# Attention and spiking feed-forward block on one core: q and v read from SBUF copies instead of PSUM

### Which function is being tuned?

```python
x = L0_attn_x                                    # [4, 1024, 128] float32
x = x + _layernorm(attn(_layernorm(x)))          # 16 heads of 8
x = x + _layernorm(ffn(_layernorm(x)))

# attn: position i keeps the scores of j = i and j = i - 1, i - 2, i - 4, ..., i - 512
raw = jnp.einsum('blhd,bmhd->bhlm', q, k)        # q, k, v = x @ W.T + b
scores = jnp.where(mask, raw, 0.0) / scale       # all others count as a score of 0
out = einsum('bhlm,bmhd->blhd', softmax(scores), v) @ Wo.T + bo

# ffn: five steps of a spiking neuron on y
h = jnp.square(jax.nn.relu(x @ W_fc.T));  y = h @ W_proj.T
mem = 0.9 * mem + y - (mem > 1);  spike = mem_new > 1     # mean of the 5 spikes
```

### Which lines change?

Six things, and new orders for all five engines' lists (the same stages, resorted; left out of the diff below):

- q and v are copied by ScalarE from PSUM to SBUF (`q_all`, `v_all`), q with its bias; for unit 0 VectorE copies q. Products and weightings read the copies. All six PSUM banks are shared by all stages.
- v's sum over a sequence comes out of the copies of v (`accum_out`), in place of small matmuls on sums of x.
- The score column that is always 0 is no longer computed: it is set to zero once. In even units the column of offset 512, empty there, goes as well.
- The shifted scores go straight into `es`, and the exponential is taken in place.
- eps enters the squares as a bias (`eps_root`) where ScalarE measures the variance, and is added by VectorE where VectorE measures it; GpSimd's addition goes.
- Buffers are shared or shortened to make room (`wfc_raw`, `wo_raw`, `center`, `squares`, `sums`, `mom`).

```diff
+        q_all, v_all = sb("q_all", [P, 2, HALF]), sb("v_all", [P, VB, L])       # VB = 3
-        qk = sb("qk", [P, 2, SLOTS, HALF])
+        qk = sb("qk", [P, 2, NK, HALF])
-        v_bank = pb("v_bank", [P, L])
-        q_bank = pb("q_bank", [P, HALF])
-        xbank = [pb(f"xbank{i}", [P, HALF]) for i in range(3)]
-        xbank += [q_bank, v_bank[:, 0:HALF], v_bank[:, HALF:L]]
+        xbank = [pb(f"xbank{i}", [P, HALF]) for i in range(6)]
...
             def rsqrt(n, g):                                                    # GpSimd
-                e.tensor_scalar(var_eps[n][:, g, 0:blocks_in], measure, eps, None, ALU.add)\
-                    .then_inc(ln_eps[n], 1)
-                pool.wait_ge(ln_eps[n], g + 1)
...
+            def queries(u):                                                     # ScalarE
+                s.activation(q_all[:, u % 2, :], xbank[bank_of["queries", u]][:, :], ACT.Identity,
+                             bias=bias_cols[:, 0:1]).then_inc(q_emptied, 1)
+            def values(u):
+                s.activation(v_all[:, u // 2 % VB, columns(u)], xbank[bank_of["values", u]][:, :], ACT.Identity,
+                             accum_out=v_sums[:, u:u + 1]).then_inc(v_emptied, 1)
...
             def products(u, g):                                                 # VectorE
-                        last = v.scalar_tensor_tensor(
-                            out=qk[:, 0, k, o:HALF], in0=q_bank[:, o:HALF], scalar=bias_cols[:, 0:1],
-                            in1=kT[:, par, 0:HALF - o], op0=ALU.add, op1=ALU.mult)
+                        last = v.tensor_tensor(out=qk[:, 0, k, o:HALF], in0=q[:, o:HALF],
+                                               in1=kT[:, par, 0:HALF - o], op=ALU.mult)
...
             def weighted_values(g, j):
-                    tokens = v_bank[:, HALF * h + CH * i0 - o:HALF * h + CH * i1 - o]
+                    tokens = v_all[:, b % VB, HALF * h + CH * i0 - o:HALF * h + CH * i1 - o]
...
             def shift_scores(u):
-                v.tensor_tensor(out=es_raw[:, :, :], in0=scores[:, 0:SLOTS, :],
+                v.tensor_tensor(out=es[:, u % 2, 0:n, :], in0=scores[:, 0:n, :],
...
             def moments(n, g, src):
+                v.tensor_scalar(var_eps[n][:, g, 0:src.shape[1]], mom[n][:, at, 0:src.shape[1], 1], eps, None,
+                                ALU.add).then_inc(ln_eps[n], 1)
...
-            def total(u):                                                       # TensorE
...
             def score(u, g):
-                k = slice(0, 8) if g == 0 else slice(8, SLOTS)
+                k = range(0, 7) if g == 0 else range(7, in_scores(u) - 1)
```

More of the change, by code:

```diff
@@ L60 @@
     ("load x", 4), ("load x", 5), ("load x", 6), ("load x", 7), ("load x", 8), ("pack 0", 0),
[L61 to L67, removed]
+    ("pack 1", 0), ("pack 2", 0), ("base to", 0), ("base from", 0), ("pack 0", 1), ("pack 1", 1),
+    ("base to", 1), ("pack 2", 1), ("base from", 1), ("pack 0", 2), ("pack 1", 2), ("base to", 2),
+    ("pack 2", 2), ("base from", 2), ("pack 0", 3), ("pack 1", 3), ("base to", 3), ("pack 2", 3),
+    ("pack 0", 4), ("pack 1", 4), ("base from", 3), ("base to", 4), ("pack 2", 4), ("base from", 4),
+    ("pack 0", 5), ("pack 1", 5), ("store", 0), ("base to", 5), ("pack 2", 5), ("base from", 5),
+    ("pack 0", 6), ("pack 1", 6), ("store", 1), ("base to", 6), ("pack 2", 6), ("pack 0", 7),
+    ("base from", 6), ("pack 1", 7), ("store", 2), ("base to", 7), ("pack 2", 7), ("base from", 7),
     ("store", 3), ("store", 4), ("store", 5), ("store", 6), ("store", 7), ("store", 8),
@@ L71 @@
     ("rsqrt in", 0), ("rsqrt in", 1), ("rsqrt in", 2), ("rsqrt in", 3), ("rsqrt in", 4), ("sum", 0),
[L72 to L93, removed]
+    ("differences", 0), ("normalise 0", 0), ("normalise 1", 0), ("rsqrt in", 5), ("normalise 2", 0),
+    ("rsqrt in", 6), ("rsqrt in", 7), ("rsqrt in", 8), ("sum", 1), ("differences", 1),
@@ new lines @@
+    ("normalise 0", 1), ("normalise 1", 1), ("normalise 2", 1), ("differences", 2), ("sum", 2),
+    ("merge 0", 0), ("normalise 0", 2), ("merge 1", 0), ("normalise 1", 2), ("merge 2", 0),
+    ("normalise 2", 2), ("merge 3", 0), ("differences", 3), ("sum", 3), ("merge 0", 1),
+    ("rsqrt mid", 0), ("normalise 0", 3), ("merge 1", 1), ("differences", 4), ("rsqrt ff", 0),
+    ("merge 2", 1), ("normalise 1", 3), ("merge 3", 1), ("normalise 2", 3), ("merge 0", 2),
+    ("normalise 0", 4), ("merge 1", 2), ("normalise 1", 4), ("merge 2", 2), ("rsqrt mid", 1),
@@ new lines @@
+    ("merge 3", 2), ("normalise 2", 4), ("differences", 5), ("merge 0", 3), ("rsqrt ff", 1),
+    ("merge 1", 3), ("rsqrt mid", 2), ("merge 2", 3), ("normalise 0", 5), ("merge 3", 3),
+    ("rsqrt out", 0), ("normalise 1", 5), ("rsqrt ff", 2), ("normalise 2", 5), ("merge 0", 4),
+    ("differences", 6), ("rsqrt mid", 3), ("merge 1", 4), ("merge 2", 4), ("normalise 0", 6),
+    ("rsqrt ff", 3), ("normalise 1", 6), ("merge 3", 4), ("rsqrt out", 1), ("merge 0", 5),
+    ("normalise 2", 6), ("merge 1", 5), ("differences", 7), ("rsqrt mid", 4), ("merge 2", 5),
@@ new lines @@
+    ("normalise 0", 7), ("merge 3", 5), ("rsqrt ff", 4), ("normalise 1", 7), ("rsqrt out", 2),
+    ("merge 0", 6), ("normalise 2", 7), ("merge 1", 6), ("rsqrt mid", 5), ("merge 2", 6),
+    ("merge 3", 6), ("rsqrt ff", 5), ("merge 0", 7), ("rsqrt out", 3), ("merge 1", 7),
+    ("merge 2", 7), ("rsqrt mid", 6), ("merge 3", 7), ("fold", 7), ("rsqrt ff", 6),
+    ("rsqrt out", 4), ("merge 0", 8), ("rsqrt mid", 7), ("merge 1", 8), ("merge 2", 8),
+    ("rsqrt ff", 7), ("merge 3", 8), ("rsqrt mid", 8), ("rsqrt ff", 8), ("rsqrt out", 5),
@@ L94 @@
+    ("rsqrt out", 6), ("square 0", 8), ("square 1", 8), ("square 2", 8), ("square 3", 8),
+    ("rsqrt out", 7), ("rsqrt out", 8),
 )
@@ new lines @@
+    ("powers in", 6), ("queries", 3), ("keys", 3), ("total", 0), ("spread 0", 0), ("values", 2),
+    ("spread 1", 0), ("exp", 1), ("spread 2", 0), ("base", 0), ("values", 3), ("norm in", 5),
+    ("total", 2), ("norm in", 6), ("base", 2), ("norm in", 7), ("exp", 2), ("turned in", 5),
+    ("norm in", 8), ("queries", 4), ("turned in", 6), ("keys", 4), ("spread 0", 1),
+    ("turned in", 7), ("queries", 5), ("spread 1", 1), ("turned in", 8), ("values", 4),
+    ("spread 2", 1), ("values", 5), ("total", 4), ("keys", 5), ("queries", 6), ("exp", 3),
@@ new lines @@
+    ("keys", 6), ("spread 0", 2), ("spread 1", 2), ("powers mid", 0), ("spread 2", 2), ("keys", 7),
+    ("exp", 4), ("powers ff", 0), ("values", 6), ("norm ff", 0), ("values", 7), ("turned ff", 0),
+    ("total", 6), ("queries", 7), ("spread 0", 3), ("spread 1", 3), ("relu 0", 0), ("square 0", 0),
+    ("exp", 5), ("base", 4), ("powers mid", 1), ("relu 1", 0), ("square 1", 0), ("relu 2", 0),
+    ("square 2", 0), ("spread 2", 3), ("relu 3", 0), ("spread 0", 4), ("square 3", 0),
+    ("powers ff", 1), ("spread 1", 4), ("powers mid", 2), ("norm ff", 1), ("signs", 0),
@@ new lines @@
+    ("turned ff", 1), ("spread 2", 4), ("powers out", 0), ("relu 0", 1), ("square 0", 1),
+    ("relu 1", 1), ("square 1", 1), ("relu 2", 1), ("square 2", 1), ("norm ff", 2), ("spread 0", 5),
+    ("exp", 6), ("powers mid", 3), ("turned ff", 2), ("relu 3", 1), ("base", 6), ("square 3", 1),
+    ("spread 1", 5), ("relu 0", 2), ("square 0", 2), ("signs", 1), ("relu 1", 2), ("spread 2", 5),
+    ("relu 2", 2), ("norm ff", 3), ("powers out", 1), ("relu 3", 2), ("turned ff", 3),
+    ("square 1", 2), ("spread 0", 6), ("square 2", 2), ("square 3", 2), ("spread 1", 6), ("exp", 7),
@@ new lines @@
+    ("powers mid", 4), ("relu 0", 3), ("square 0", 3), ("relu 1", 3), ("square 1", 3), ("signs", 2),
+    ("relu 2", 3), ("square 2", 3), ("relu 3", 3), ("spread 2", 6), ("square 3", 3),
+    ("powers out", 2), ("norm ff", 4), ("spread 0", 7), ("spread 1", 7), ("turned ff", 4),
+    ("signs", 3), ("relu 0", 4), ("square 0", 4), ("relu 1", 4), ("relu 2", 4), ("square 1", 4),
+    ("relu 3", 4), ("square 2", 4), ("square 3", 4), ("spread 2", 7), ("norm ff", 5),
+    ("turned ff", 5), ("signs", 4), ("relu 0", 5), ("square 0", 5), ("relu 1", 5), ("relu 2", 5),
@@ new lines @@
+    ("square 1", 5), ("norm ff", 6), ("square 2", 5), ("relu 3", 5), ("square 3", 5),
+    ("turned ff", 6), ("relu 0", 6), ("square 0", 6), ("signs", 5), ("norm ff", 7), ("relu 1", 6),
+    ("relu 2", 6), ("square 1", 6), ("relu 3", 6), ("square 2", 6), ("square 3", 6),
+    ("turned ff", 7), ("norm ff", 8), ("signs", 6), ("relu 0", 7), ("turned ff", 8), ("relu 1", 7),
+    ("square 0", 7), ("relu 2", 7), ("square 1", 7), ("relu 3", 7), ("square 2", 7), ("relu 0", 8),
+    ("square 3", 7), ("relu 1", 8), ("relu 2", 8), ("relu 3", 8), ("signs", 7), ("signs", 8),
@@ L136 @@
[L136 to L146, removed]
-    ("max", 7), ("shift", 7), ("residual", 4), ("weights 4", 5), ("sum", 7), ("weights 5", 5),
@@ L154 @@
-    ("final", 4), ("residual", 7), ("moments ff", 7), ("moments mid", 8), ("moments out", 5),
```

(161 more changed lines are left out.)

133 lines of the change are left out of this document (43 added, 90 removed), and 31 rows, old and new, of tables (ACT_ORDER, PE_ORDER).

### Where does the old version spend its time?

How to read it: one execution, slowest core, us unless ns; L and a number is a source line. 1 busy time by engine, 2 the same in 40 slices (tenths; PEclk the granted TensorE clock), 3 DMA queues, 4 the chain that set the end, 5 groups by cost and what they waited for, 6 DMA issues and landing times.

```text
span 212.0 us, 3784 instructions
## 1 busy us (share of the span) xinstructions
PE 179.3 (85%) x1178; PEld 88.7 (42%) x1178; DVE 167.2 (79%) x403; ACT 129.3 (61%) x390; POOL 163.9 (77%) x198
## 2 busy tenths in 40 slices
PE   7847989586596587899999987999999899999960
PEld 5412444123224134444444623544556445465750
DVE  6657595989989998999997999967965968643063
ACT  2489396835304043874879357488649459688970
POOL 7343076587999999999899999999899989833252
PEclk9995788859679799999999999999999999999995
DMA  4950003996995877897795498599698460101002
GB/s 116 299 132 2 0 3 79 227 220 162 229 218 136 193 186 194 201 217 177 200 225 111 124 227 190 160 232 218 177 231 207 112 153 2 46 6 49 0 27 74
DMA packets 18389, 30.51 MB, mean 144 GB/s; under 512 B 2753, under 2 KB 15042, under 8 KB 16322
## 3 DMA queue, kind: packets, MB, share of 16 engines
q10 hardware_dynamic: 4176, 22.22, 46.4%
q1 hardware_dynamic: 14194, 8.07, 13.9%
HBM read 25.17 MB, written 5.11 MB: 143 GB/s over the span
## 4 chain that ended last, share of the span: by engine, by line
POOL 34%; PE 22%; DMA 14%; issue 11%; DVE 8%; ACT 7%; ACTq 1%; POOLq 1%; SPq 0%; DVEq 0%
POOL ws L655 18%; DMA packed<-wt 10%; DMA ws<-packed 5%; PE scores L1149 4%; POOL wt L605 4%; PE xbank L1191 3%; POOL wt L594 3%; PE xbank L1227 3%; ACT marks L821 3%; DVE qk L882 2%; PE xbank L1100 2%; POOL rstd_in L575 1%; POOL wqkv_raw L618 1%; PE xbank L1172 1%; PE q_bank L1182 1%
## 5 line engine op out<-in xcount | busy, mean ns | idle before, releaser
L655 POOL TENSOR_TENSOR ws<-ws 128x1024 f32<-128x1024 f32 (+1 forms) x36 | 76.2, 2119 | 3.0 <-DVE ws L943 2.1
L943 DVE TENSOR_TENSOR ws<-v_bank,ws 128x896 f32<-128x896 f32 (+4 forms) x54 | 47.8, 901 | 5.3 <-DMA ws<-packed 5.3
L1149 PE MATMUL scores<-qk,head_sum 128*32 128x512 f32 (+1 forms) x256 | 31.9, 642 | 9.1 <-DVE qk L882 6.2
L882 DVE SCALAR_TENSOR_TENSOR qk<-q_bank,bias_cols,kT 128x512 f32<-128x512 f32 (+9 forms) x40 | 24.8, 685 | 2.2 <-PE q_bank L1093 2.2
L1191 PE MATMUL xbank<-hid,wproj 128*128 128x512 f32 (+1 forms) x56 | 24.8, 542 | 0.0
L888 DVE SCALAR_TENSOR_TENSOR qk<-q_bank,bias_cols,kT 128x1024 f32<-128x1024 f32 x20 | 24.4, 1267 | 0.2 <-PE q_bank L1093 0.2
L1172 PE MATMUL xbank<-wo,ws 128*64 128x128 f32 x312 | 24.1, 283 | 0.0
L1182 PE MATMUL xbank<-xnT_ff,wfc 128*128 128x512 f32 (+1 forms) x48 | 23.5, 579 | 0.0
L1149 PEld LDWEIGHTS scores<-qk,head_sum 128*32 128x32 f32 x256 | 8.4, 132 | 30.6 <-issue 14.0
L812 ACT ACTIVATE hid<-hid 128x512 f32<-128x512 f32 (+1 forms) x32 | 19.1, 606 | 2.9 <-DMA packed<-wt 2.5
L821 ACT ACTIVATE marks<-xbank,sign_bias 128x512 bf16<-128x512 f32 (+1 forms) x35 | 18.7, 638 | 1.2 <-PE xbank L1191 1.2
(11 more groups left out here) (134 smaller groups left out, 333.0 us busy)
## 6 DMA issues: line engine op xcount, KB each, us to landing
ws<-packed ACTq DMA_DIRECT2D x16, 1024.0 KB, 8.4
ws<-packed ACTq DMA_DIRECT2D x4, 768.0 KB, 9.7
packed<-wt SPq DMA_DIRECT2D x16, 128.0 KB
ws<-packed ACTq DMA_DIRECT2D x4, 512.0 KB, 7.9
x_all<-x SPq DMA_DIRECT2D x7, 256.0 KB, 5.2
out<-x_all SPq DMA_DIRECT2D x7, 256.0 KB, 2.7
packed<-wt SPq DMA_DIRECT2D x4, 96.0 KB
x_all<-x SPq DMA_DIRECT2D x2, 128.0 KB, 2.6
```

Of the source, the lines that this page charges most:

```text
L655: e.tensor_tensor(out=a, in0=a, in1=b, op=ALU.add).then_inc(merged, 1)
L882: last = v.scalar_tensor_tensor(out=qk[:, 0, k, o:HALF], in0=q_bank[:, o:HALF], scalar=bias_cols[:, 0:1], in1=kT[:, par, 0:HALF - o], op0= ...
L943: return v.tensor_tensor(out=w, in0=steps_of(tokens, o - o2, slots, [CH, i1 - i0], [1, CH]), in1=w, op=ALU.mult)
L1149: last = t.matmul(scores[32 * j:32 * j + 32, k, :], head_sum[:, half, :], qk[:, u % 2, k, tok:tok + CH], start=half == 0, stop=half == 1)
```

### How fast was the old version?

| | |
|---|---|
| time, median of 2 runs | 216.35 us (214.47 to 218.23) |
| profiled execution: its own time, its span | 213.96 us, 212.0 us |
| busy: PE, DVE, ACT, POOL | 179.3, 167.2, 129.3, 163.9 us |
| mean granted TensorE clock | 0.926 of full speed |
| chain that ended last, by engine | POOL 34%, PE 22%, DMA 14%, issue 11%, DVE 8%, ACT 7% |
| its largest lines | POOL `ws` L655 (merge) 18%, DMA `packed<-wt` 10%, DMA `ws<-packed` 5% |

### What did the forecast say?

VectorE and GpSimd, busy side by side nearly all the time between 40 and 160 us, were taken to bound the kernel; 216 + 45 - 8 = 253 us, with 252 us predicted, range 208 to 285.

### Did it help?

New time over old: 1.2608, so slower.

The changed kernel takes 269.23 us (median of 11 runs, 267.55 to 271.11) where the kernel before took 216.06 us (10 runs): a ratio of 1.2608, 95% interval 1.252 to 1.2696. A kernel's executions fall into fast and slow ones (the kernel before took 211.35 to 218.23 us), and the ratios here compare the fast ones alone, so 1.2608 lies above 269.23 / 216.06, while differences in us are taken between medians of all runs. The profiled execution's span is 265.5 us, against 212.0 us before.

What follows compares the result with a forecast made beforehand.

Steps and rivals of the forecast that it cites:

- the turns: VectorE's products and weightings and GpSimd's merges, normalisations and differences, all reading SBUF, alternate; 0.70 for slower by over 2%.
- The first, 45 us: Between 40 and 160 us, 75.6 us of VectorE's and 89.1 of GpSimd's work alternate: 164.7 in 120, some 45 us more.
- The second term: GpSimd loses 36 eps additions of some 228 ns each, nearly all in its line: 8 us back.
- The strongest other side: VectorE and GpSimd read SBUF side by side freely, GpSimd sheds 8 us: about 207 us; 0.24 for faster by over 2%.

### Why was the prediction right?

**The main cause.** The forecast was a slower kernel, 252 us in a range of 208 to 285, because VectorE's products and weightings would read both operands from SBUF, and would then take turns with GpSimd's instructions that read SBUF too. Measured were 269.23 us, 1.2608 times the time before (1.252 to 1.2696), and this is the cause. With nothing changed in the old kernel but those operands the time went from 213.25 to 272.56 us. With GpSimd's merges, normalisations and differences made into plain writes, the changed kernel took 226.15 us, and products and weightings had their old lengths. (The 13 us that remain fit writes that came out longer than the work they stood for; no run shows it.) The forecast held the turns for likelier than not (7 in 10 for a slower kernel), since no row of the kernel before showed such a pair. The Trainium skill ("SBUF — State Buffer", "Who interferes with whom") says that a VectorE instruction with two SBUF inputs contends with a GpSimd instruction that reads SBUF and not with one that only writes it; the trace agrees on both, with weightings of up to 3.38 us beside merges that read and 48.2 us in all beside writes.

**The size: two terms were off, both to the same side**, so the forecast came out 17 us short. The first, 45 us, was the sum of the two engines' colliding work between 40 and 160 us, 164.7 us, less the 120 us there. The operands alone cost 59.3 us (272.56 - 213.25). The sum took those 120 us as full of colliding work; 112.9 us of them were. Added up from the starts and lengths in the trace of the kernel before, VectorE's products and weightings, short ones included, ran at the same time as GpSimd's merges, normalisations and differences for 62.1 us, 56.2 us of it in that stretch. By parts it is some 29 us for the products and 34 us for the weightings, and the operands of each, moved alone, cost 31.9 and 30.7 us. So the time that overlapped would have been the better estimate here of what taking turns costs. The sum also left out VectorE's 28 short weightings, which went from 4.5 us (197 ns each) to 18.4 us (691 ns each), and GpSimd's sums, which went from 8.9 to 20.1 us.

**The second term was 8 us given back**, for the 36 additions of eps (the constant added to each variance, some 228 ns a time) that GpSimd lost. What the whole rest of the change gave back, new orders, shared banks, the sum of v and the score columns among it, is the difference between the operands alone (272.56 us, ratio 1.281) and all of it (269.23 us, ratio 1.2608): 3 to 4 us. The forecast overlooked that 22 of the additions moved to VectorE, where they take 8.6 us in the changed kernel, and VectorE now heads the chain of waits at 45%, with GpSimd at 15%. That this is why less came back is argued from the profile; no run isolated the additions.

**The strongest other side** was that both engines read SBUF as freely as before, for 207 us. It fell: with the products' operand moved alone the kernel took 245.16 us, with the weightings' alone 243.90 us, and each time, of VectorE's products and weightings, only the group that was moved grew.

**What held.** VectorE's instructions kept their own length: weightings of 896 columns took 1.08 us before and take 1.08 us after, where no merge is in the way. The forecast counted one SBUF operand in each old instruction; the old products read two, k and a bias column of one element per partition, and still none of the 20 large ones took over 1284 ns beside GpSimd's work, so here the bias column did not count as one. ScalarE had room for the copies: 143.0 us busy in a span of 265.5 us.

**What came with it.** TensorE's mean granted clock fell from 0.926 to 0.805 of 2.4 GHz; between 40 and 200 us it was 0.75, a mix of stretches at 2.4 and at 1.2 GHz, with TensorE busy 117.19 of 160 us. No run held the clock fixed, so its share of the loss is not measured. But VectorE was busy 159.57 of those 160 us, so a slower TensorE can have held it up there for 0.43 us at most, and TensorE's share of the chain of waits went down, from 22% to 17%.

### What carries over to other kernels?

Where VectorE and GpSimd both run nearly all the time, look at where each operand lies before moving one: a VectorE instruction with one operand in PSUM ran freely beside GpSimd here, and the same one with both in SBUF waited its turn. The price isn't seen in the instruction's own length; it is about the time in which the two engines' colliding work overlapped before (62.1 us in the trace here, 59.3 us lost), some 30 us for each 50 us of VectorE's work moved. In a trace, compare shortest, median and longest of a group: if the shortest stays and the longest grow by up to one instruction of the other engine, that points to a collision and not to a slower operation.
